# The first two projection units as plain block products, and the weight sums at a unit's end

### Which function is being tuned?

```python
q, k, v = (proj(wq), proj(wk), proj(wv))             # x @ w.T, 16 heads of 128
q = (q @ fq1_w.T + fq1_b) * (q @ fq2_w.T + fq2_b)
k = (k @ fk1_w.T + fk1_b) * (k @ fk2_w.T + fk2_b)
kv = cumsum over chunks of k.T @ v                   # state of linear attention
o = qc @ kv_before + tril(qc @ kc.T) @ vc            # then RMS norm, @ wo.T
x = layernorm(x + o)
x = layernorm(x + ffn(x))                            # 8-bit activations, ternary weights
```

### What does the change do?

Units 0 and 1 (k and v of the first two heads, block 0) are done as plain 2 x 2 block products: 16 of them (8 for each unit) instead of 14, into all eight PSUM banks, in the order in which the quarters of x are loaded; they need no sums. The weights of unit 1 and the feature-map weights are loaded earlier. The feature maps of unit 0 run in another order between them. For all later units the four weight sums of unit n + 1 move on DVE: from between the feature-map multiplications of unit n to behind `read_u3` (the first) and `read_w2` (the other three). The counts of the semaphore `ws` move by two units.

```diff
+FSTEP0 = ((0, 1), (1, 1), (0, 0), (1, 0))
+PLAIN = [(u, h, half, kh) for half, kh in ((0, 0), (1, 0), (1, 1), (0, 1)) for u in (0, 1) for h in (0, 1)]
+PBANK = {(0, 0, 1): 4, (0, 1, 1): 5, (0, 0, 0): 0, (0, 1, 0): 3,
+         (1, 0, 1): 6, (1, 1, 1): 7, (1, 0, 0): 1, (1, 1, 0): 2}
...
+            def plain(i):
+
+                u, h, half, kh = PLAIN[i]
+                if (half, kh) == (0, 0) and h == 0:
+                    e.wait_ge(S[f"wl{u}"], 16)
+                if u == 0 and h == 0:
+                    e.wait_ge(S[f"xl{2 * kh + half}"], 64)
+                so = (2 * h + kh) * 1024
+                xm = xmove(0, 2 * kh + half)
+                for k in range(8):
+                    m = e.matmul(PS[PBANK[u, h, half]][:, :], slot[u][:, so + k * 128:so + (k + 1) * 128],
+                                 xm[:, k * 512:(k + 1) * 512], start=(kh == 0 and k == 0),
+                                 stop=(kh == 1 and k == 7))
+                if i not in PSILENT:
+                    m.then_inc(S["prod"], 1)
...
-            for n in range(NU):
+            for i in range(12):
+                plain(i)
+            fmap(0, 0)
+            fmap(0, 1)
+            for i in range(12, 16):
+                plain(i)
+            fmap(0, 2)
+            for n in range(2, NU):
                 for p in range(7):
                     product(n, p)
+                    if n == 2 and p == 0:
+                        fmap(0, 3)
                     between(n, p)
...
+            def read_plain(u, half, by):
+
+                e.wait_ge(S["prod"], PDONE[u, 1, half])
+                e.tensor_copy(head_half(evict_to(u), 1, half),
+                              PS[PBANK[u, 1, half]][:, :]).then_inc(S["dr"], by)
...
-                if n + 1 < NU:
-                    wsum(n + 1, 0)
-                    wsum(n + 1, 1)
                 if own and kind == 2:
                     norm(j - 1, 0)
...
                 if fm_n is not None:
                     fmul(fm_n, 0)
-                if n + 1 < NU:
-                    wsum(n + 1, 2)
...
                 if fm_n is not None:
                     fmul(fm_n, 1)
-                if n + 1 < NU:
-                    wsum(n + 1, 3)
...
                 if real:
                     read_u3(n)
+                if n + 1 < NU:
+                    wsum(n + 1, 0)
                 if own and kind == 0:
                     mask(j - 1, 0)
                     before_chunk(j - 1, 1)
                 if real:
                     read_w2(n)
+                if n + 1 < NU:
+                    for i in range(1, 4):
+                        wsum(n + 1, i)
                 if own and kind == 0:
                     mask(j - 1, 1)
                     before_chunk(j - 1, 2)
...
             xsums(0, 0)
-            wsum(0, 0)
-            wsum(0, 1)
             xsums(0, 1)
-            wsum(0, 2)
-            wsum(0, 3)
+            read_plain(0, 1, 1)
+            read_plain(1, 1, 2)
+            fmul(0, 0)
+            fmul(0, 1)
             xsums(0, 2)
             xsums(0, 3)
-            for n in range(NU + 3):
+            read_plain(0, 0, 1)
+            read_plain(1, 0, 2)
+            fmul(0, 2)
+            wsum(2, 0)
+            wsum(2, 1)
+            fmul(0, 3)
+            wsum(2, 2)
+            wsum(2, 3)
+            for n in range(2, NU + 3):
                 unit(n)
...
             wload(0)
-            for i in range(8):
+            for i in range(4):
                 xload(0, i)
+            wload(1)
+            for i in range(4, 8):
+                xload(0, i)
+            e.dma_start(out=Z["fTs"][:, :], in_=W["fT"]).then_inc(S["fst"], 16)
...
             for i in range(8, 16):
                 xload(0, i)
-            wload(1)
-            e.dma_start(out=Z["fTs"][:, :], in_=W["fT"]).then_inc(S["fst"], 16)
             wload(2)
```

More of the change, by code:

```diff
@@ L49, with fstep @@
 FSTEP = ((0, 0), (1, 1), (0, 1), (1, 0))
+FSTEP0 = ((0, 1), (1, 1), (0, 0), (1, 0))
+PLAIN = [(u, h, half, kh) for half, kh in ((0, 0), (1, 0), (1, 1), (0, 1)) for u in (0, 1) for h in (0, 1)]
+PBANK = {(0, 0, 1): 4, (0, 1, 1): 5, (0, 0, 0): 0, (0, 1, 0): 3,
+         (1, 0, 1): 6, (1, 1, 1): 7, (1, 0, 0): 1, (1, 1, 0): 2}
+PSILENT = (5, 6)
+PDONE = {PLAIN[i][:3]: i + 1 - len([k for k in PSILENT if k <= i]) for i in range(8, 16)}
+def fstep(n):
+    return FSTEP0 if n == 0 else FSTEP
 def ffn_items():
@@ L236, in product @@
                 s = slot[n % 3]
-                first = n == 16 * b
+                first = n == max(16 * b, 2)
                 if p == 0:
                     e.wait_ge(S[f"wl{n % 3}"], 16 * (n // 3 + 1))
-                    if n >= 2:
-                        e.wait_ge(S["ar"], 4 * (n - 1))
+                    e.wait_ge(S["ar"], 4 * (n - 1) if n > 2 else 6)
                     if first:
@@ L244, in product @@
                 if p == 1:
-                    e.wait_ge(S["ws"], 4 * n + 1)
-                    if n >= 1:
-                        e.wait_ge(S["dr"], 3 * n)
+                    e.wait_ge(S["ws"], 4 * (n - 2) + 1)
+                    e.wait_ge(S["dr"], 3 * n)
                     if first:
@@ L250, in product @@
                 if p == 2:
-                    e.wait_ge(S["ws"], 4 * n + 2)
+                    e.wait_ge(S["ws"], 4 * (n - 2) + 2)
                     e.wait_ge(S["ar"], 4 * n + 1)
@@ L255, in product @@
                 if p == 3:
-                    if n >= 1:
-                        e.wait_ge(S["dr"], 3 * n - 2)
+                    e.wait_ge(S["dr"], 3 * n - 2)
                     if first:
@@ L260, in product @@
                 if p == 4:
-                    e.wait_ge(S["ws"], 4 * n + 3)
+                    e.wait_ge(S["ws"], 4 * (n - 2) + 3)
                     e.wait_ge(S["ar"], 4 * n + 3)
@@ L265, in product @@
                 if p == 5:
-                    e.wait_ge(S["ws"], 4 * n + 4)
+                    e.wait_ge(S["ws"], 4 * (n - 2) + 4)
                     e.wait_ge(S["ar"], 4 * n + 2)
@@ L281, in product @@
                 m.then_inc(S["prod"], 1)
+            def plain(i):
[12 more added lines that the diff above has]
+                    m.then_inc(S["prod"], 1)
             def fmap(n, s):
                 kind = unit_of(n)[0]
-                h, half = FSTEP[s]
+                h, half = fstep(n)[s]
                 step = 4 * fidx(n) + s
@@ L289, in fmap @@
                     e.wait_ge(S["fst"], 16)
-                if (h, half) == (1, 0):
+                if n == 0:
+                    e.wait_ge(S["ar"], 2 if half == 1 else 6)
+                    e.wait_ge(S["dr"], 1 if s < 3 else 4)
+                elif (h, half) == (1, 0):
                     e.wait_ge(S["ar"], 4 * n + 4)
@@ L388, in between @@
                 if n < 48:
-                    if unit_of(n)[0] == 2 and p < 4:
+                    if n > 1 and unit_of(n)[0] == 2 and p < 4:
                         fmap(n - 1, p)
@@ L675, in xsums @@
                         e.wait_ge(S["prod"], 7 * (16 * b - 1) + 3)
+                if i == 2 and b == 0:
+                    e.wait_ge(S["prod"], 6)
                 if i == 3:
@@ L1090, in _, with copy_plain @@
             e.preload_act_table_set("natural_log_exp_and_others")
+            def copy_plain(u, half):
+                e.wait_ge(S["prod"], PDONE[u, 0, half])
+                e.copy(head_half(evict_to(u), 0, half),
+                       PS[PBANK[u, 0, half]][:, :]).then_inc(S["ar"], 2)
             def copy_p1(n):
                 e.wait_ge(S["prod"], 7 * n + 1)
-                if n > 0:
-                    e.wait_ge(S["dr"], 3 * n - 2)
+                e.wait_ge(S["dr"], 3 * n - 2)
                 e.copy(Z["tp1"][:, :], PS[n % 2][:, :]).then_inc(S["ar"], 1)
@@ L1099, in copy_w1 @@
                 e.wait_ge(S["prod"], 7 * n + 2)
-                if n > 0:
-                    e.wait_ge(S["dr"], 3 * n - 1)
+                e.wait_ge(S["dr"], 3 * n - 1)
                 e.copy(Z["tw1"][:, :], PS[3][:, :]).then_inc(S["ar"], 1)
@@ L1150, in root_ @@
                 e.activation(r[:, :], r[:, :], AF.Exp, scale=-0.5).then_inc(S["rt"], 1)
-            for n in range(NU + 3):
+            copy_plain(0, 1)
+            copy_plain(1, 1)
+            t1(0, 0)
+            t1(0, 1)
+            copy_plain(0, 0)
+            copy_plain(1, 0)
+            t1(0, 2)
+            t1(0, 3)
+            for n in range(2, NU + 3):
                 kind, j = ((0, 2)[n % 2], None) if n < 48 else ((n - 48) % 3, (n - 48) // 3)
@@ L1346, in wload @@
                 if n >= 3:
-                    e.wait_ge(S["prod"], 7 * (n - 2))
+                    e.wait_ge(S["prod"], 7 * (n - 2) if n > 3 else PDONE[0, 1, 0])
                 kind, j, b = unit_of(n)
```

### Where does the old version spend its time?

The page is one execution under the profiler, slowest core; times in us unless marked ns, Lnnn a source line. Parts: engine busy times, 40 slices in busy tenths (PEclk is TensorE's granted clock), DMA queues, the critical chain, the costliest instruction groups (busy, mean ns, idle before and its releaser), DMA issues.

```text
span 2421.0 us, 39112 instructions; the slowest of 8 cores (2400.7 to 2421.0 us)
## 1 busy us (share of the span) xinstructions
PE 2302.3 (95%) x12944; PEld 1227.5 (51%) x12944; DVE 1403.3 (58%) x2346; ACT 956.4 (40%) x1348; POOL 142.2 (6%) x277
## 2 busy tenths in 40 slices
PE   4999699999999999998979999999999999999995
PEld 1444244444444444443434655657466574655655
DVE  3444444454455566545645766667566675666668
ACT  0222122222222444434555444454444445445355
POOL 2000000000010000000000000000000000000000
PEclk9999899999999999998989999999999999999998
DMA  9999978978887767765344444444444444444444
GB/s 131 135 139 138 87 133 136 151 117 141 135 147 133 129 115 120 116 185 164 59 79 88 87 87 88 86 88 86 88 87 87 88 86 88 87 87 88 86 82 155
DMA packets 191744, 266.90 MB, mean 110 GB/s; under 512 B 154688, under 2 KB 154816, under 8 KB 167104
## 3 DMA queue, kind: packets, MB, share of 16 engines
q0 software_dynamic: 38224, 201.48, 48.2%
q1 hardware_dynamic: 153328, 62.93, 14.4%
HBM read 419.70 MB, written 16.78 MB: 180 GB/s over the span
## 4 chain that ended last, share of the span: by engine, by line
PE 89%; DMA 4%; ACT 2%; DVE 2%; issue 2%; POOL 0%; DVEq 0%; ACTq 0%; POOLq 0%; SPq 0%
PE ps L277 34%; PE ps L518 32%; PE ps L572 15%; PE ps L428 3%; DMA ktm<-k 2%; PE ps L306 2%; DMA slot<-wqkv 2%; PE ps L302 1%; PE ps L317 1%; DMA wop<-wo 1%; PE ps L617 0%; DMA sgn<-wff 0%; PE ps L383 0%; POOL raw L1357 0%; ACT sgn L1202 0%
## 5 line engine op out<-in xcount | busy, mean ns | idle before, releaser
L277 PE MATMUL ps<-raw,slot 128*128 128x512 f16 x2304 | 535.8, 381 | 23.2 <-DMA raw<-xT 23.1
L518 PE MATMUL ps<-raw,sgn 128*128 128x512 f16 x2048 | 464.5, 380 | 14.6 <-ACT sgn L1202 12.8
L1202 ACT ACTIVATE sgn<-sgn 128x1024 bf16<-128x1024 bf16 x384 | 386.4, 1048 | 166.2 <-DMA sgn<-wff 166.2
L277 PE MATMUL ps<-xsum,slot 128*128 128x512 f16 x1728 | 408.3, 382 | 14.4 <-DVE slot L651 7.5
L277 PEld LDWEIGHTS ps<-raw,slot 128*128 128x128 f16 x2304 | 221.5, 98 | 281.8 <-issue 32.9
L518 PE MATMUL ps<-xsum,sgn 128*128 128x512 f16 x1536 | 352.4, 379 | 1.1 <-ACT ptp L1253 1.1
L518 PEld LDWEIGHTS ps<-raw,sgn 128*128 128x128 bf16 x2048 | 200.5, 98 | 253.7 <-issue 18.2
L868 DVE TENSOR_TENSOR sgn<-sgn 128x1024 bf16<-128x1024 bf16 x384 | 262.2, 683 | 86.9 <-ACT sgn L1202 86.8
L1021 DVE TENSOR_TENSOR acc<-ps,acc 128x512 f32<-128x512 f32 x420 | 271.9, 684 | 12.7 <-PE ps L572 9.5
L277 PEld LDWEIGHTS ps<-xsum,slot 128*128 128x128 f16 x1728 | 165.0, 98 | 208.3 <-issue 24.7
L518 PEld LDWEIGHTS ps<-xsum,sgn 128*128 128x128 bf16 x1536 | 150.2, 98 | 182.5 <-issue 1.5
(11 more groups left out here) (128 smaller groups left out, 1859.5 us busy)
## 6 DMA issues: line engine op xcount, KB each, us to landing
sgn<-wff POOLq DMA_DIRECT2D x96, 1024.0 KB, 8.8
slot<-wqkv POOLq DMA_DIRECT2D x72, 1024.0 KB, 8.8
raw<-xT POOLq DMA_DIRECT2D x64, 256.0 KB, 11.5
wo<-woT POOLq DMA_DIRECT2D x32, 256.0 KB, 9.7
acc<-xres SPq DMA_DIRECT2D x8, 1024.0 KB, 11.3
out<-acc SPq DMA_DIRECT2D x8, 1024.0 KB, 4.2
wop<-wo SPq DMA_DIRECT2D x5, 1024.0 KB, 13.0
wop<-wo SPq DMA_DIRECT2D x2, 1536.0 KB, 7.9
```

The lines of the kernel that those rows point to most:

```text
L277: m = e.matmul(PS[bank][:, :], s[:, so + k * 128:so + (k + 1) * 128], xm[:, k * 512:(k + 1) * 512], start=(k == 0 and FRESH[p]), stop=(k = ...
L518: mm = e.matmul(PS[bank][:, :], s[:, so + k * 128:so + (k + 1) * 128], xm[:, k * 512:(k + 1) * 512], start=(k == 0 and FRESH[p]), stop=(k ...
L1202: e.sign(t, t).then_inc(S["sg"], 1)
```

### How fast was the old version?

| | before |
|---|---|
| median of 3 runs | 2418.05 us (2414.71 to 2441.84) |
| the profiled execution's own time | 2423.22 us |
| span of its slowest core (core 7) | 2421.0 us |
| spans of the eight cores | 2400.7 to 2421.0 us |
| PE / DVE / ACT busy, core 7 | 95% / 58% / 40% |
| PE busy in 0 to 20, 20 to 40, 40 to 60 us | 0.04, 9.84, 14.41 us |
| PE busy in 60 to 80 us | 20.00 us |
| PE busy in 242 to 275 us, core 0 / core 7 | 31.42 / 11.94 us |

### Did it help?

The kernel now needs 1.0% more time.

| | before | changed |
|---|---|---|
| median of 17 runs each | 2414.71 us | 2439.59 us |
| lowest run | 2412.24 us | 2436.14 us |
| ratio | | 1.010, 95% interval 1.0084 to 1.0117 |
| the profiled execution's own time | 2423.22 us | 2447.74 us |
| span of its slowest core | 2421.0 us (core 7) | 2446.1 us (core 6) |

The change makes the kernel 1.0% slower, 24.9 us. In some executions of any of the kernels here the cores of one half of the chip take longer at a lower granted clock; the medians count these executions and the ratios leave them out, which matters most for the first four experiments, beside which the kernel before had a median of 2437.76 us and a lowest run of 2413.08 us in 25 runs. The last row of the table says where: a stretch in which PE was always busy before now has a hole of up to 43 us, of another size on each core.

What follows compares the result with a forecast made beforehand. The prediction took transfers to bound the first units and PE the rest, with slack around DVE. It summed 2418 - 8.5 + 11 to about 2420 us, 8 times in 10 between 2404 and 2434.

Steps and rivals of the forecast that it cites:

- The start: First units, bound by transfers: unit 2's second product comes at about 62.5 us instead of 71.02, 8.5 us won.
- The end of a unit: Last quarter, seven units with scores: three weight sums delay the second mask, some 1.6 us per unit, 11 us lost.
- The sum: Whole kernel: 2418 - 8.5 + 11, about 2420 us; chance of staying within 1%: 0.91.
- The strongest case for slower: Sums hold PE up in all 23 last-quarter units, 1.6 us each: about 2446 us; slower by over 1%: 0.05.

Runs made afterwards that it cites:

- the first four experiments: Changed kernel: v transpose after k, 2440.8 us; unit 4 load later, 2476.12; v held and sums back, 2434.25; kernel before with only sums moved, 2421.58.

### Why was the prediction wrong?

The main cause of the measured outcome is the burst of weight loads that the new start makes. Units 0 and 1 now finish together, their two weight buffers come free together, and two large loads are issued 3.5 us apart just ahead of the first k transpose (the DMA that turns the k of the first two heads within SBUF). The transpose then lands late, by up to 55.2 us, and PE stands still behind it. With one of these two loads cut to a thirty-second and all else of the change left, the kernel took 2414.34 us instead of 2439.59 us, beside 2415.19 us of the kernel before.

**The start: right in kind, a little too small.** The prediction put the second product of unit 2 at about 62.5 us instead of 71.02 us, a gain of 8.5 us. It began at 61.59 us on that core, a gain of 9.4 us. The 16 more matmuls did not eat the gain: PE idled 4.98 us for parts of x between 20 and 60 us on this core, where before it had idled 15.75 us for parts of x, for sums and for a read out of PSUM.

**The end of a unit: right in kind, a little too large.** The prediction said that three weight sums between DVE's read of the sixth product and the second mask hold PE up by 1.6 us in seven units, 11 us in all. PE's wait for the masks rose from 0.8 to 10.3 us, that is by 9.5 us, at most 1.6 us a time. The same rise, to 10.3 us, was measured with the sums moved alone in the old kernel; the lowest time of that kernel was 6.2 us above that of the kernel before.

**The sum: the step that failed.** The prediction added these two terms to the old time, 2418 - 8.5 + 11, and held that behind the start PE itself is the bound and DVE has slack around it. From the start on it had no term for a wait on a transfer. The two terms do about cancel: the kernel with the small load has both and took 2414.34 us, ratio 1.0008 (0.9965 to 1.0051). What is missing is a third: the order of issue of the DMAs. The prediction looked at when the loads for the first units land and never at when the next loads are released. In the old kernel a weight buffer came free once per unit (on core 7 loads at 55.93 and 69.99 us), and the k transpose at 65.77 us ran in the gap between them and landed in 5.1 us. In the changed kernel (core 6) the loads are issued at 55.92 and 59.37 us, the transpose at 62.99 us stands behind both, and the load of unit 5, at 72.76 us, comes before it is through. It then took 55.2 us to land. DVE may not overwrite its source until then and waits 45.2 us, and PE waits 42.95 us for DVE.

**Why the largest wait counts.** In the profiled execution the wait is 3.9 to 45.2 us by core, and span less wait is 2397.7 to 2401.8 us on all eight cores. The metric takes the slowest core, so a wait of widely scattered length is paid near its largest value: the 15 quickest of the 17 runs lie between 2436.14 and 2447.74 us.

**The strongest case for slower** that the prediction named, sums holding PE up in more units (2446 us), has nearly the measured time and is not what happened: PE's waits for masks are 10.3 us in all, on core 6 too, and PE waits for no weight sum.

What was tried as an explanation and fell: that two transposes in flight together slow each other down. With the v transpose held until the k transpose had landed, the k transpose still took 19.8 to 46.9 us; and with the fourth unit's load issued later, both transposes, about 1.7 us apart, landed in 5.0 to 7.6 us on all cores. That the crawl takes the next load as well is shown by the run that kept the two loads in front and held back the third: the k transpose landed in 14.6 to 16.6 us on all cores, and the wait was 4.7 to 6.6 us. Its time, 2457.77 us, was worse, with a ratio of 1.0151 (1.0025 to 1.0276), since held loads were late for later units (36.7 us of waiting on the slowest core).

The loads are issued from GpSimd and the transposes from SyncE, and one holds up the other. The Trainium skill, DMA: Bandwidth & Descriptors, in the section Issuing engines are not separate DMA queues, says that such transfers "will ultimately run on the same 16 DMA engines and interleave with each other". The traces agree: on core 6, from 66 to 74 us, the loads have 98.4% of the engines and the transposes 3.8%, 142 packets of the 2080 that one transpose has. From 72 to 78 us, with the third load issued at 72.76 us, the transposes moved 893 packets on that core; with the third load held back they moved 3770.

What stays open is why the packets crawl, at 0.28 us each instead of 0.023 us, once a load joins them in midstream, and why the length differs so much by core. The runs show when it happens, not what the engines do then.

### What carries over to other kernels?

When a change lets two buffers come free at the same moment, list what is issued at that moment and what comes behind it in the shared DMA engines; a transfer that others must wait for (here a transpose whose source is overwritten next) should find a gap between the large loads. Here the gain at the start was lost because the spacing of the later transfers was not kept. Ask too which buffer the late transfer holds: the source of the v transpose has two buffers, and on the slowest core no wait is put down to it, though it was as slow as that of k. Whether a second buffer for `k2` would end the loss, or only move the wait to the reader of the transpose, was not tried. And with a metric of the slowest core, a wait that scatters from 4 to 45 us costs its upper end; look at all cores, as one core (2401.6 us here) may show no loss at all.

### What did the runs show of the hardware?

All transposes here have 2080 packets (0.52 MB). In the kernel before, the first k transpose ran with little beside it and landed in 4.3 to 5.1 us by core, and the first v transpose, issued 0.3 us behind one weight load, in 12.5 to 14.2 us. With two loads ahead and no third the k transpose took 14.6 to 16.6 us, and with two loads ahead and a third arriving 13.9 to 55.2 us, in one execution. The Trainium skill, Advanced Engine Details and Errata, in the section X-Bar Transpose (TRN2), says that transposes are as fast as regular transfers. For a transpose by itself the trace agrees (0.52 MB in 4 us with 74.1% of the engines' time, where the loads moved 1.29 MB in 8 us with 98.4%). The measurement differs where they are mixed: in the crawl the transposes moved 0.25 MB in 20 us with 86.2% of the engines' time, while the loads moved 0.75 MB with 40.4%.

The kernel before is not free of this either: in its profiled execution PE of core 7 stood still for 21.07 us up to 269.45 us, behind a DVE that waited 21.05 us for a weight load and then 2.92 us for a k transpose, while six cores had no such wait. That this is the same crawl is likely from the look of it (a v transpose at 232.22 us right behind a weight load at 231.85 us, with 39.5 us to landing, and the next load at 244.83 us), but it was not tested.
